# TensorE's order in the dense part of a graph network: constants' product, next transposes, wait, other products

## The chip, the cores and the metric

The kernel runs on one core of a Trainium2 chip. The metric is the device time of one execution in microseconds (us). The core has a matrix engine (TensorE, PE in the profile), a vector engine (VectorE, DVE), an activation engine (ScalarE, ACT), a general engine (GpSimd, POOL) and DMA queues. Each engine takes its own instructions in the order in which they are written, and waits for others by semaphores.

## What is computed

The reference is a graph convolution network over 50,000 nodes with 128 features and 12,500 edges. It takes one convolution, four evaluations of a residual function with two convolutions each (a Runge-Kutta step), a last convolution and a layer norm:

```python
def f(z):
    z1 = _l2norm(_gcn_conv(z, Wf1, bf1, src, dst, dinv))
    return _gcn_conv(z1, Wf2, bf2, src, dst, dinv) + z
x = _l2norm(_gcn_conv(node_embedding, W1, b1, src, dst, dinv))
k1 = f(x)
k2 = f(x + 0.5 * k1)
k3 = f(x + 0.5 * k2)
k4 = f(x + k3)
x = x + (k1 + 2.0 * k2 + 2.0 * k3 + k4) / 6.0
return _gcn_conv(x, W2, b2, src, dst, dinv)        # then layernorm(input + this)
```

Most nodes have no edge of their own. The kernel first computes every node as if it had none (the dense part, whose work is matrix products, row norms and scalings), and then repairs the nodes that edges reach (the edge part).

## The kernel before

**Tiles and lanes.** The dense part cuts the nodes into 40 iterations of 5 lanes; a lane holds 256 rows as 2 groups of 128. Each lane goes through six steps (0 to 5): step 0 is the first product (`w1`), step 1 the second (`a1w`), steps 2 to 4 the products with `nw1`, `nw2`, `nw` that accumulate into the same PSUM bank, and step 5 the output products (`gw` of the input rows, `fw` of the summed directions). Every engine runs the same loop over 30 positions per iteration (`SLOTS`), and the list `ORDER` (line 472) says which step of which lane stands at a position. Counted as (step, lane), positions 0 to 29 are:

```text
 0 to  4: (0,0) (5,1) (4,2) (2,3) (1,4)     5 to  9: (1,0) (0,1) (5,2) (3,3) (2,4)
10 to 14: (2,0) (1,1) (0,2) (4,3) (3,4)    15 to 19: (3,0) (2,1) (1,2) (5,3) (4,4)
20 to 24: (4,0) (3,1) (2,2) (0,3) (5,4)    25 to 29: (5,0) (4,1) (3,2) (1,3) (0,4)
```

A lane's next step comes 5 positions later, so its results have about four positions to come back to TensorE.

**One step of one lane.** The weights and data are split in a high and a low part, and a product is three matmuls (`three_products`, line 122). A step goes: TensorE transposes the lane's rows into a PSUM tile `TB` (line 134, four 128x128 transposes, two in step 0, none in step 1); ScalarE casts that to the high part (`HI` or `XH`, lines 659 and 657); VectorE subtracts to get the low part (`LO` or `XL`, lines 723 and 720); TensorE adds a matmul of constants (a bias row against `ones_of`, 512 columns: lines 610, 616, 622, 629) and the three-part products (line 127) in the lane's bank `MB`; VectorE makes `U` of it (lines 734 and 740), or in step 5 the result `R` (lines 747 and 752); ScalarE squares and sums `U` (line 674) and takes a root (678); VectorE inverts it to the scale `S` (762 and 768); GpSimd scales `U` to the next direction `WO` or `WE` (line 836), which the lane's next transposes read, and keeps the sum `WS` (845, 849; in step 4 VectorE does, line 774). Step 5 also has a variance (786 to 794) on VectorE and a final scaling `Y` on ScalarE (696).

**The order of each engine.** It is written out by hand, by offsets to the position k. TensorE: transposes of slot k+1, then all products of slot k. ScalarE: high part of k+1, squares of k-1, then what belongs to k-2 and the `Y` of k-4. VectorE: `U` or `R` of k-1, low part of k+1, variance of k-1, scale of k-2, shifts of k-3. GpSimd: direction and sum of k-2. SyncE issues the stores of results and the loads of `xt`.

**Extra work on GpSimd.** In iterations 1 to 10 (`set_rows`) it also issues two indirect DMAs at every second position and some copies, in 11 to 20 (`get_rows`) one; in the rest nothing.

**Where TensorE waits.** In `transposes`, for the direction of the slot (`w_done`, `ws_done`, `x_in`). In `products`, for the low part of the slot (`low`, or `squared` in step 1) ahead of its first instruction, which is the constants' matmul. In step 5 the six `gw` matmuls read `XH` and `XL`, which were made in step 0 of the same lane; only the twelve `fw` matmuls read `HI` and `LO` of step 5.

Of the kernel before, what the change touches and what calls it, by code (L numbers as in the profile page):

```python
# [5 lines left out]
def bass_gnn_rk4_resnorm(  # L6
# [34 lines left out]
    H = W1.shape[1]  # L41
# [3 lines left out]
    G = 2  # L45
# [44 lines left out]
    with ctx:  # L90
        def sb(name, shape, dt, c=ctx):
            return c.enter_context(nc.sbuf_tensor(name, shape, dt))

        def pb(name, shape, dt, c=ctx):
            return c.enter_context(nc.psum_tensor(name, shape, dt))
# [4 lines left out]
        w1 = [sb(f"w1_{p}", [P, H], fp32r) for p in ("hi", "lo")]  # L100
        a1w = [sb(f"a1w_{p}", [P, H], fp32r) for p in ("hi", "lo")]
# [20 lines left out]
        def three_products(out_, high_, low_, weight, blocks, start, stop=True, resumed=False):  # L122

            terms = [(part, w_, b) for b in range(blocks)
                     for part, w_ in ((low_, weight[0]), (high_, weight[1]), (high_, weight[0]))]
            for m, (part, w_, b) in enumerate(terms):
                mm = nc.tensor.matmul(out_, part(b), w_[:, b, :] if blocks > 1 else w_[:, :],  # L127
                                      start=start and m == 0, stop=stop and m == len(terms) - 1,
                                      skip_group_check=resumed)
            return mm  # L130

        def transpose(out_, in_):

            return nc.tensor.transpose(out_, in_, ident[:, :])  # L134

        def wait(eng, s_, value):

            if not isinstance(value, int) or value > 0:
                eng.wait_ge(s_, value)
# [13 lines left out]
        bias_y = sb("bias_y", [P, G, H], fp32r, dense)  # L153
        bias_r = sb("bias_r", [P, G, H], fp32r, dense)
        bias_d = sb("bias_d", [P, G, H], fp32r, dense)
        bias_p = sb("bias_p", [P, 2, G, D], fp32r, dense)
        ones_of = [sb(f"ones_of{n}", [P, P], fp32r, dense) for n in range(3)]
# [4 lines left out]
        with ExitStack() as c:  # L162
# [25 lines left out]
            start = sb("start", [ET, P], fp32, c)  # L188
# [213 lines left out]
        with ExitStack() as c:  # L402
# [3 lines left out]
            XH = [sb(f"XH{l}", [P, G, P], fp32r, c) for l in range(LANES)]  # L406
            XL = [sb(f"XL{l}", [P, G, P], fp32r, c) for l in range(LANES)]
# [29 lines left out]
            MB = [pb(f"MB{l}", [P, G * H], fp32, c) for l in range(LANES)]  # L437

            def lane_sems(name):
                return [sem(f"{name}{l}", c) for l in range(LANES)]  # L440
# [10 lines left out]
            low = lane_sems("low")  # L451
            squared = lane_sems("squared")
# [3 lines left out]
            res_done = lane_sems("res_done")  # L456
# [17 lines left out]
            def slot(i, k):  # L474


                ahead, k = divmod(k, SLOTS)
                s, l, earlier = ORDER[k]
                n = (i, ahead - earlier)
                if isinstance(i, int):  # L480
                    n = (i + ahead - earlier, 0)
                    if not 0 <= n[0] < (ITERS if l == 0 else ITERS - 1):
                        return None
                return s, l, n

            def turn(k):

                return TB[k % TURN]

            def count(n, per_tile, m):  # L490


                i, distance = n
                return i * per_tile + (distance * per_tile + m)

            def passes(eng, position, unrolled_end=2):

                def iteration(i):
                    for k in range(SLOTS):
                        position(i, k)  # L500

                iteration(0)
                iteration(1)
                with eng.Fori(2, ITERS + 1 - unrolled_end) as i:
                    iteration(i)
                for i in range(ITERS + 1 - unrolled_end, ITERS + 1):
                    iteration(i)
# [71 lines left out]
            @block.tensor  # L579
            def _(pe):  # L580
                def transposes(i, k):
                    if slot(i, k) is None:
                        return
                    s, l, n = slot(i, k)
                    if s == 1:
                        return
                    if s == 0:
                        pe.wait_ge(x_in[l], count(n, 16, 16))
                        for g in range(G):
                            mm = transpose(turn(k)[:, g * P:(g + 1) * P], xt[:, l, g, 0:D])  # L590
                    else:
                        if s == 5:
                            pe.wait_ge(ws_done[l], count(n, 3, 3))
                        else:
                            pe.wait_ge(w_done[l], count(n, 3, s - 1))
                        of = (WO, WE, WO, WS)[s - 2][l]
                        for g in range(G):
                            for b in range(KB):
                                mm = transpose(turn(k)[:, (b * G + g) * P:(b * G + g + 1) * P], of[:, g, b * P:(b + 1) * P])
                    mm.then_inc(transposed[l], 1)  # L600

                def products(i, k):
                    if slot(i, k) is None:
                        return
                    s, l, n = slot(i, k)
                    flat = "p g h -> p (g h)"
                    if s == 0:
                        pe.wait_ge(low[l], count(n, 5, 1))
                        wait(pe, res_done[l], count(n, 2, 0))
                        nc.tensor.matmul(MB[l][:, :], ones_of[0][:, :], bias_y[:, :, :].rearrange(flat), start=True, stop=False)  # L610
                        for g in range(G):
                            mm = three_products(MB[l][:, g * H:(g + 1) * H], lambda b: XH[l][:, g, :], lambda b: XL[l][:, g, :],
                                                w1, 1, False, g == G - 1)
                    elif s == 1:
                        pe.wait_ge(squared[l], count(n, 5, 1))
                        nc.tensor.matmul(MB[l][:, :], ones_of[0][:, :], bias_r[:, :, :].rearrange(flat), start=True, stop=False)
                        for g in range(G):
                            mm = three_products(MB[l][:, g * H:(g + 1) * H], lambda b: XH[l][:, g, :], lambda b: XL[l][:, g, :],
                                                a1w, 1, False, g == G - 1)
                    elif s < 5:  # L620
                        pe.wait_ge(low[l], count(n, 5, s))
                        nc.tensor.matmul(MB[l][:, :], ones_of[s - 2][:, :], bias_d[:, :, :].rearrange(flat), start=s == 2, stop=False,  # L622
                                         skip_group_check=s > 2)
                        for g in range(G):
                            mm = three_products(MB[l][:, g * H:(g + 1) * H], lambda b: HI[l][:, b, g, :],
                                                lambda b: LO[l][:, b, g, :], (nw1, nw2, nw)[s - 2], KB, False, g == G - 1, s > 2)
                    else:
                        pe.wait_ge(low[l], count(n, 5, 5))
                        nc.tensor.matmul(MB[l][:, :], ones_of[0][:, :], bias_p[:, :, :, :].rearrange("p a g d -> p (a g d)"),
                                         start=True, stop=False)  # L630
                        for g in range(G):
                            three_products(MB[l][:, (G + g) * D:(G + g + 1) * D], lambda b: XH[l][:, g, :],
                                           lambda b: XL[l][:, g, :], gw, 1, False, False)
                        for g in range(G):
                            mm = three_products(MB[l][:, g * D:(g + 1) * D], lambda b: HI[l][:, b, g, :],
                                                lambda b: LO[l][:, b, g, :], fw, KB, False, g == G - 1)
                    mm.then_inc(product[l], 1)

                def position(i, k):
                    if isinstance(i, int) and (i, k) == (0, 0):  # L640
                        transposes(0, 0)
                    transposes(i, k + 1)
                    products(i, k)

                passes(pe, position)

            @block.scalar
# [1087 lines left out]
```

## Time and profile before

| | |
|---|---|
| time, median of 3 runs | 5043.62 us (5041.65 to 5053.26) |
| the profiled execution | 5039.01 us, of which the span is 5037.4 us |
| busy in the span | PE 81%, PE weight loads 70%, DVE 68%, ACT 58%, POOL 57% |
| granted clock of TensorE, mean | 0.941 |
| dense part | its full iterations run from 109 to 2,716 us of the span |

In the profile a row of the timeline gives the start in us from the span's start, the duration in us, the engine, the line, the operation with output and inputs, a count, and in square brackets how long the engine had been idle and which instruction released it. Matmuls are pipelined: the duration of one is longer than the distance to the next start, so distances are read from the starts. Granted clock 1.00 is 2.4 GHz.

### The profile page before, as it was taken

The page shows a single profiled execution, that of the slowest core. Times are in us where ns is not written, and L with a number is a line of the kernel's source. Part 1 is how long each engine was busy: PE and PEld are TensorE (multiplying, and loading weights), DVE is VectorE, ACT ScalarE, POOL GpSimd, SP SyncE. Part 2 cuts the span into 40 slices and gives each one's busy share as a digit, 9 for nine tenths or more (in the row PEclk, how much of TensorE's full clock was granted, in tenths as well). Part 3 has the DMA queues.
Part 4 walks back from the last instruction along what each step waited for, and adds up shares of the span by engine and source line. Part 5 has one row for each costly group of instructions (what it writes and reads, how often), then busy time and mean ns, then how long its engine had stood idle before and what let it go on. Part 6 is the DMA issues. An engine that isn't in the chain of part 4 may idle for free. (4 is left out here: it accounts for less than half of the span.)

```text
span 5037.4 us, 105596 instructions
## 1 busy us (share of the span) xinstructions
PE 4088.9 (81%) x26399; PEld 3502.9 (70%) x26399; DVE 3423.4 (68%) x10495; ACT 2921.4 (58%) x10370; POOL 2877.3 (57%) x2822
## 2 busy tenths in 40 slices
PE   5888888888888888888898576767879788776887
PEld 4777777777788888888888465654765674565476
DVE  5667676777777777777777466873774684687376
ACT  2555555666666666666666255555666786555633
POOL 2777767555554443444444276545647656676677
PEclk8999999999999999999999688789999999898999
DMA  1444443322222222222222333445556666675633
GB/s 58 115 121 123 114 122 111 115 106 106 103 107 107 108 108 108 107 108 105 109 109 108 108 66 76 134 132 175 169 150 198 215 208 181 202 220 170 191 102 88
DMA packets 550294, 650.02 MB, mean 129 GB/s; under 512 B 65784, under 2 KB 414795, under 8 KB 550058
## 3 DMA queue, kind: packets, MB, share of 16 engines
q1 hardware_dynamic: 489066, 504.73, 29.5%
q0 software_dynamic: 61120, 144.14, 12.1%
q8 instruction: 33, 0.54, 0.0%
q14 instruction: 75, 0.61, 0.0%
HBM read 253.89 MB, written 395.56 MB: 129 GB/s over the span
## 5 line engine op out<-in xcount | busy, mean ns | idle before, releaser
L674 ACT ACTIVATE square<-U 128x256 f32<-128x256 f32 x1568 | 639.9, 410 | 488.5 <-DVE U L740 385.3
L836 POOL TENSOR_TENSOR WO<-U,S 128x512 f32<-128x512 f32 x392 | 407.2, 1042 | 876.3 <-DVE S L768 796.6
L1265 PE MATMUL AB<-GA,SM 128*128 128x256 f32 (+1 forms) x2000 | 615.7, 392 | 267.1 <-DMA GA<-table_w,src_row 95.0
L723 DVE TENSOR_TENSOR LO<-TB,HI 128x512 fp32r<-128x512 f32 x784 | 540.9, 690 | 407.8 <-ACT HI L659 401.1
L1270 PE MATMUL AB<-CR,M 128*128 128x256 f32 (+1 forms) x2000 | 651.6, 409 | 189.7 <-ACT CR L1367 183.9
L659 ACT CAST HI<-TB 128x512 fp32r<-128x512 f32 x784 | 452.5, 577 | 567.2 <-PE TB L134 566.9
L1201 POOL DMA_INDIRECT GA<-table_w,src_row x600 | 586.3, 977 | 322.7 <-issue 155.1
L127 PE MATMUL MB<-nw_hi,LO 128*128 128x256 f32 x2352 | 673.4, 286 | 0.0
L127 PE MATMUL MB<-nw_lo,HI 128*128 128x256 f32 x2352 | 673.1, 286 | 0.0
L127 PE MATMUL MB<-nw_hi,HI 128*128 128x256 f32 x2352 | 672.3, 286 | 0.0
L1270 PEld LDWEIGHTS AB<-CR,M 128*128 128x128 f32 x2000 | 338.4, 201 | 402.6 <-ACT CR L1367 385.5
L1265 PEld LDWEIGHTS AB<-GA,SM 128*128 128x128 f32 x2000 | 362.5, 206 | 356.3 <-issue 217.6
L1545 DVE TENSOR_TENSOR WB<-AB,ZT 128x512 f32<-128x512 f32 (+1 forms) x500 | 317.7, 635 | 412.7 <-ACT CR L1367 402.8
L1367 ACT COPY CR<-AB 1x256 f32<-1x256 f32 (+1 forms) x1000 | 332.6, 333 | 454.7 <-PE AB L1270 453.9
L127 PEld LDWEIGHTS MB<-nw_lo,HI 128*128 128x128 f32 x2352 | 454.2, 193 | 27.7
L740 DVE SCALAR_TENSOR_TENSOR U<-U,MB 128x512 f32<-128x512 f32 x588 | 401.1, 682 | 86.4 <-PE MB L127 80.5
L127 PEld LDWEIGHTS MB<-nw_hi,LO 128*128 128x128 f32 x2352 | 455.6, 194 | 0.0
L127 PEld LDWEIGHTS MB<-nw_hi,HI 128*128 128x128 f32 x2352 | 454.4, 193 | 0.0
L836 POOL TENSOR_TENSOR WE<-U,S 128x512 f32<-128x512 f32 x196 | 204.5, 1043 | 303.7 <-DVE S L768 302.9
L1393 ACT ACTIVATE WB<-UB,shrunk 128x256 f32<-128x256 f32 x400 | 200.2, 501 | 233.5 <-DVE UB L1609 233.2
L134 PE MATMUL TB<-ident,WO 128*128 128x128 f32 x1568 | 255.5, 287 | 55.6 <-POOL WO L836 54.3
L622 PE MATMUL MB<-bias_d,ones_of 128*128 128x512 f32 x588 | 283.4, 482 | 20.0 <-DVE LO L723 12.6
(311 smaller groups left out, 12330.0 us busy)
## 6 DMA issues: line engine op xcount, KB each, us to landing
table_w<-WO SPq DMA_DIRECT2D x390, 256.0 KB, 2.0
table_w<-ZT SPq DMA_DIRECT2D x300, 256.0 KB
B<-table_w SPq DMA_DIRECT2D x300, 256.0 KB, 4.2
table_w<-WE SPq DMA_DIRECT2D x195, 256.0 KB, 2.0
table_ws<-WS SPq DMA_DIRECT2D x195, 256.0 KB, 2.0
table_x<-xt SPq DMA_DIRECT2D x195, 132.0 KB, 1.8
table_ws<-ZT SPq DMA_DIRECT2D x100, 256.0 KB
xt<-in_x_dram SPq DMA_DIRECT2D x195, 128.0 KB, 2.3
```

The costliest lines, as they stand in the source:

```text
L127: mm = nc.tensor.matmul(out_, part(b), w_[:, b, :] if blocks > 1 else w_[:, :], start=start and m == 0, stop=stop and m == len(terms) - 1, ...
L622: nc.tensor.matmul(MB[l][:, :], ones_of[s - 2][:, :], bias_d[:, :, :].rearrange(flat), start=s == 2, stop=False, skip_group_check=s > 2)
L659: nc.scalar.copy(HI[l][:, :, :, :], turn(k)[:, :].rearrange("p (b g r) -> p b g r", b=KB, g=G)).then_inc(high[l], 1)
L674: sq = nc.scalar.activation(square[l][:, g, :], of, ACT.Square, scale=SHRINK_OF[s], accum_out=norm2[l][:, g:g + 1])
L723: nc.vector.tensor_tensor(LO[l][:, :, :, :], turn(k)[:, :].rearrange("p (b g r) -> p b g r", b=KB, g=G), HI[l][:, :, :, :].bitcast(fp32), ...
L740: nc.vector.scalar_tensor_tensor(out=U[l][:, :, :], in0=U1[l][:, :, :], scalar=(3.0, 7.0, 11.0)[s - 2], in1=MB[l][:, :].rearrange("p (g h) ...
L836: nc.gpsimd.tensor_tensor(to[:, :, :], of[:, :, :], S[l][:, :].unsqueeze(2).to_broadcast([P, G, H]), ALU.mult).then_inc(w_done[l], 1)
L1201: pool.indirect_dma_start(out=GA[r][:, g, 0:width(s)], out_offset=None, in_=table_, in_offset=bass.IndirectOffsetOnAxis(ap=rows_[:, u * G ...
L1265: nc.tensor.matmul(AB[v % 2][:, g, 0:w], SM[v % 2][:, g, :], GA[v][:, g, 0:w], start=True, stop=False)
L1270: nc.tensor.matmul(AB[p][:, g, 0:w], M0[p][:, g, :], CR[1 - g][:, 0:w], start=False, stop=True).then_inc(summed, 1)
L1367: nc.scalar.copy(CR[g][0:1, 0:w], AB[p][0:1, g, 0:w]).then_inc(carried, 1)
L1545: nc.vector.tensor_tensor(WB[r][:, :, 0:w], AB[p][:, :, 0:w], ZT[:, bass.ds(u * G, G), 0:w], ALU.add).then_inc(own_added, 1)
```

## The change

`products` is cut in two. The constants' matmul of slot k goes into a new function `constants`, which TensorE calls ahead of the transposes of slot k+1. It keeps the waits that guard the bank (`res_done` in step 0, `squared` in step 1). The wait for the low part stays in `products`, behind the next transposes, and now stands behind the constants' matmul. In step 5 it also moves behind the six `gw` matmuls, directly ahead of the twelve `fw` matmuls. No instruction of another engine changes, and TensorE's matmuls are the same in number and kind.

```diff
+                def constants(i, k):
+                    s, l, n = slot(i, k)
+                    if s == 0:
+                        wait(pe, res_done[l], count(n, 2, 0))
+                    elif s == 1:
+                        pe.wait_ge(squared[l], count(n, 5, 1))
+                    if 1 < s < 5:
+                        nc.tensor.matmul(MB[l][:, :], ones_of[s - 2][:, :], bias_d[:, :, :].rearrange("p g h -> p (g h)"),
+                                         start=s == 2, stop=False, skip_group_check=s > 2)
+                    elif s == 5:
+                        nc.tensor.matmul(MB[l][:, :], ones_of[0][:, :], bias_p[:, :, :, :].rearrange("p a g d -> p (a g d)"),
+                                         start=True, stop=False)
+                    else:
+                        nc.tensor.matmul(MB[l][:, :], ones_of[0][:, :], (bias_y, bias_r)[s][:, :, :].rearrange("p g h -> p (g h)"),
+                                         start=True, stop=False)
...
                     if s == 0:
                         pe.wait_ge(low[l], count(n, 5, 1))
-                        wait(pe, res_done[l], count(n, 2, 0))
-                        nc.tensor.matmul(MB[l][:, :], ones_of[0][:, :], bias_y[:, :, :].rearrange(flat), start=True, stop=False)
...
                     else:
-                        pe.wait_ge(low[l], count(n, 5, 5))
-                        nc.tensor.matmul(MB[l][:, :], ones_of[0][:, :], bias_p[:, :, :, :].rearrange("p a g d -> p (a g d)"),
-                                         start=True, stop=False)
                         for g in range(G):
                             three_products(MB[l][:, (G + g) * D:(G + g + 1) * D], lambda b: XH[l][:, g, :],
                                            lambda b: XL[l][:, g, :], gw, 1, False, False)
+                        pe.wait_ge(low[l], count(n, 5, 5))
                         for g in range(G):
                             mm = three_products(MB[l][:, g * D:(g + 1) * D], lambda b: HI[l][:, b, g, :],
                                                 lambda b: LO[l][:, b, g, :], fw, KB, False, g == G - 1)
...
                 def position(i, k):
                     if isinstance(i, int) and (i, k) == (0, 0):
                         transposes(0, 0)
+                    constants(i, k)
                     transposes(i, k + 1)
                     products(i, k)
```

## Rows read from the trace of the kernel before

**Rows 1.** The page's busy times: us, share of the span, instructions.

```profile
PE 4088.9 (81%) x26399; PEld 3502.9 (70%) x26399; DVE 3423.4 (68%) x10495; ACT 2921.4 (58%) x10370; POOL 2877.3 (57%) x2822
```

**Rows 2.** Windows, three stretches: length, busy and instructions by engine, clock, DMA.

```profile
109.20:884.50 775.30, 640.47 (x4500) 580.58 (x4500) 535.84 (x1600) 424.49 (x1652) 559.79 (x520) 0.94 0.43 118
884.50:1573.40 688.90, 608.86 (x4500) 547.16 (x4500) 498.79 (x1600) 424.49 (x1652) 382.69 (x370) 1.00 0.29 106
1573.40:2716.00 1142.60, 1023.34 (x7650) 927.21 (x7650) 846.86 (x2720) 723.41 (x2806) 479.82 (x425) 1.00 0.29 108
```

**Rows 3.** Waits of PE, third stretch: us in total, times, longest.

```profile
PE MB L610 <- DVE XL L720: 31.2, 51, 0.8
PE MB L629 <- DVE LO L723: 28.1, 51, 0.8
```

**Rows 4.** Timeline around position 1 (step 5, lane 1) of one iteration.

```profile
1978.37 0.65 PE L134 MATMUL TB<-ident,WO 128*128 128x128 f32 x4 [0.37 <-POOL WO L836]
...
1979.53 0.50 PE L629 MATMUL MB<-bias_p,ones_of 128*128 128x512 f32 x1 [0.50 <-DVE LO L723]
...
1979.86 0.22 PE L127 MATMUL MB<-gw_hi,XL 128*128 128x128 f32 x1
...
1980.17 1.04 POOL L836 TENSOR_TENSOR WO<-U,S 128x512 f32<-128x512 f32 x1 [0.50 <-DVE S L768]
...
1980.48 0.27 PE L127 MATMUL MB<-fw_hi,LO 128*128 128x128 f32 x1
...
1981.82 0.62 PE L134 MATMUL TB<-ident,WO 128*128 128x128 f32 x4
...
1982.48 0.59 ACT L659 CAST HI<-TB 128x512 fp32r<-128x512 f32 x1 [1.32 <-PE TB L134]
...
1983.10 0.69 DVE L723 TENSOR_TENSOR LO<-TB,HI 128x512 fp32r<-128x512 f32 x1
```

**Rows 5.** Timeline of PE: a constants' matmul right behind other products.

```profile
1511.74 0.41 PE L622 MATMUL MB<-bias_d,ones_of 128*128 128x512 f32 x1
1511.99 0.29 PE L127 MATMUL MB<-nw_hi,LO 128*128 128x256 f32 x1
```

**Rows 6.** Timeline around positions 7, 18 and 24 of the same iteration.

```profile
1991.96 0.69 DVE L723 TENSOR_TENSOR LO<-TB,HI 128x512 fp32r<-128x512 f32 x1 [0.87 <-ACT HI L659]
...
1992.71 0.50 PE L629 MATMUL MB<-bias_p,ones_of 128*128 128x512 f32 x1 [0.41 <-DVE LO L723]
...
1993.18 1.04 POOL L836 TENSOR_TENSOR WO<-U,S 128x512 f32<-128x512 f32 x1 [0.25 <-issue]
...
1995.01 0.62 PE L134 MATMUL TB<-ident,WO 128*128 128x128 f32 x4
...
2015.75 0.50 PE L629 MATMUL MB<-bias_p,ones_of 128*128 128x512 f32 x1
...
2018.05 0.62 PE L134 MATMUL TB<-ident,WO 128*128 128x128 f32 x4
...
2030.32 0.50 PE L629 MATMUL MB<-bias_p,ones_of 128*128 128x512 f32 x1 [0.75 <-DVE LO L723]
...
2030.89 1.04 POOL L836 TENSOR_TENSOR WO<-U,S 128x512 f32<-128x512 f32 x1 [8.00 <-DVE S L768]
...
2032.62 0.62 PE L134 MATMUL TB<-ident,WO 128*128 128x128 f32 x4
```

**Rows 7.** Timeline, second stretch, the directions ahead of position 9's transposes.

```profile
1246.28 2.04 POOL L836 TENSOR_TENSOR WO<-U,S 128x512 f32<-128x512 f32 x2
...
1247.38 0.66 PE L134 MATMUL TB<-ident,WO 128*128 128x128 f32 x4
```

**Rows 8.** Timeline of PE, first stretch, behind a long idle time.

```profile
531.40 0.89 PE L134 MATMUL TB<-ident,WE 128*128 128x128 f32 x4 [2.06 <-POOL WE L836]
...
532.51 0.41 PE L127 MATMUL MB<-nw_hi,LO 128*128 128x256 f32 x1
532.73 0.41 PE L127 MATMUL MB<-nw_lo,HI 128*128 128x256 f32 x1
```

More of the change, by code:

```diff
@@ L600, in transposes @@
                     mm.then_inc(transposed[l], 1)
+                def constants(i, k):
+                    if slot(i, k) is None:
+                        return
+                    s, l, n = slot(i, k)
[12 more added lines that the diff above has]
+                                         start=True, stop=False)
                 def products(i, k):
@@ L605, in products @@
                     s, l, n = slot(i, k)
-                    flat = "p g h -> p (g h)"
                     if s == 0:
                         pe.wait_ge(low[l], count(n, 5, 1))
-                        wait(pe, res_done[l], count(n, 2, 0))
-                        nc.tensor.matmul(MB[l][:, :], ones_of[0][:, :], bias_y[:, :, :].rearrange(flat), start=True, stop=False)
+                    if s < 2:
                         for g in range(G):
                             mm = three_products(MB[l][:, g * H:(g + 1) * H], lambda b: XH[l][:, g, :], lambda b: XL[l][:, g, :],
[L613 to L619, printed above, removed]
+                                                (w1, a1w)[s], 1, False, g == G - 1)
                     elif s < 5:
                         pe.wait_ge(low[l], count(n, 5, s))
-                        nc.tensor.matmul(MB[l][:, :], ones_of[s - 2][:, :], bias_d[:, :, :].rearrange(flat), start=s == 2, stop=False,
-                                         skip_group_check=s > 2)
                         for g in range(G):
```

## The prediction, made before the changed kernel was run

> **What bounds the kernel now.** I read the page first: TensorE is the busiest engine, 4088.9 us of 5037.4, and no engine is full [rows 1]. The change touches only the dense part, so next I cut that part into windows. An iteration has 450 matmuls (30 of constants, 90 transposes, 330 others), so the counts say 10, 10 and 17 iterations, of 775.30/10 = 77.5, 68.9 and 1142.60/17 = 67.2 us [rows 2]. The three stretches differ by GpSimd's extra work. In the third TensorE is busy 1023.34/17 = 60.2 us of 67.2; 7.0 us per iteration are idle. The view of TensorE's waits names them: among the largest are the low parts of step 0 (31.2 us) and of step 5 (28.1 us in 51 waits over 17 iterations, three each) [rows 3].
>
> An idle engine is not yet a bound, so I followed one iteration back on the timeline, at every instruction to the later of its two predecessors: the one on its engine, or the one that it waits for. At position 1 the low part releases TensorE at 1979.53; TensorE does constants, `gw` and `fw` and goes on to the transposes of position 3 at 1981.82; ScalarE casts at 1982.48 after 1.32 us idle, VectorE starts the low part at 1983.10 [rows 4]. From there the chain goes on in VectorE's queue (variance, scale, `U`), through ScalarE's squares, root and `Y`, to the cast and the low part of position 7 at 1991.96, which VectorE starts after 0.87 us idle [rows 6]. The same figure repeats at 7, 18 and 24. In between, the chain passes TensorE by transposes alone (position 16, released by GpSimd, and 22) and once by the products of position 10. So a loop of small waits through all engines sets the 67.2 us, not TensorE. In the third stretch the chain enters TensorE four times at the low part of a step 5 and leaves it each time by the transposes two positions on. In the second it does so at 1, 7 and 24, in the first at 1 and 24; the rest of the loop there is GpSimd's queue with its indirect DMAs.
>
> **What moving the constants does alone.** Before, TensorE's order was: transposes k+1, wait k, constants k, others k, transposes k+2. Now: constants k, transposes k+1, wait k, others k, constants k+1, transposes k+2. A path that enters at the wait of k and leaves by the transposes of k+2 loses constants k and gains constants k+1. One that enters by transposes and leaves by transposes holds as many constants as before. Only a path that leaves by the end of the products is shorter, by one constants' matmul. In a stream that is 1511.99 - 1511.74 = 0.25 us [rows 5]; behind a wait 1979.86 - 1979.53 = 0.33 [rows 4]. Since the chain leaves by transposes at nearly every pass, this part is worth about nothing. The 0.08 between 0.33 and 0.25 is the restart of TensorE after idling. Between 0 and 0.08 can be saved for each of 4 x 17 + 3 x 10 + 2 x 10 = 118 passes, so 0 to 9 us; I take 0, since the first `fw` matmul must now restart in the same way.
>
> The Trainium skill (TensorE: Matmul & The Clock Gate, "Step-by-step: what each phase is for") says that TensorE pulls weight loads ahead of running matmuls while matmuls keep their order. By it the constants' weights load under the products before, but the `fw` weights are the low part itself, whose load can't run ahead; the restart is moved, not saved. With it the sum is what I take, without it 9 us less.
>
> **What the moved wait of step 5 does.** Here is the gain. The six `gw` matmuls take 1980.48 - 1979.86 = 0.62 us [rows 4] and no longer stand behind the low part. From the low part to the transposes of k+2 the path was 1981.82 - 1979.53 = 2.29 us [rows 4]. It is now twelve `fw` matmuls, 1981.82 - 1980.48 = 1.34, and the next constants, 0.25: 1.59 us, 0.70 less, if TensorE is through with `gw` when the low part lands and nothing else holds the transposes. Pass by pass:
> - Position 1: TensorE's transposes of position 2 start at 1978.37 and end by 1978.37 + 0.65 = 1979.02, so `gw` would end by 1979.64, and somewhat sooner since matmuls overlap: about when the low part lands (1979.53). The transposes of position 3 also need GpSimd's direction, which ends at 1980.17 + 1.04 = 1981.21 [rows 4]. So they start near 1981.27 and not 1981.12: 0.55 gained.
> - Position 7: 0.41 us idle, so `gw` would end near the low part's landing. The direction ends at 1994.22, the transposes went at 1995.01 [rows 6]. With the 0.06 from release to start: 0.68 to 0.73; I take 0.65.
> - Position 18: the constants went with no idle [rows 6]. TensorE's own queue is as late as the low part. `gw` then still takes its 0.62; only what stood as slack is won. I take 0.2, bounds 0 and 0.4.
> - Position 24: 0.75 us idle; the direction ends at 2031.93, the transposes went at 2032.62 [rows 6]: 0.63.
>
> That makes 2.0 us per iteration in the third stretch, 17 x 2.0 = 34. It also asks whether something else is late next on the way. At each joint I compared the two predecessors: behind the transposes of these four passes the cast's other predecessor, ScalarE's queue, is done earlier than what is gained, 1.32 us at position 1 [rows 4]. VectorE's queue does arrive with the cast, but with `R`, which itself comes from the end of the same products and gains at least as much.
>
> In the second stretch position 7 gains nothing: GpSimd makes two directions back to back from 1246.28. The first, which the transposes of position 9 need, ends half way, near 1246.28 + 2.04/2 = 1247.30, and they start at 1247.38 [rows 7]. There 0.55 + 0.63 = 1.2 us, 12 us in 10 iterations. In the first stretch the same two passes, 12 us. GpSimd's work follows from a scale that the same chain feeds, so the gain passes through it. The bounds for the two stretches together are 0 (GpSimd's queue takes it all up) and 40 (2.0 each).
>
> **The sum.** 34 + 12 + 12 = 58 us off the profiled execution's 5039.01, so 4981. The median of the runs lies 4.6 us above that execution: 4986 us. Nothing is added: no DMA is moved, the guards of the bank (`res_done`, `squared`) were signalled some positions before, and each bank's last reader is done before the slot's own transposes are released, so the constants' matmul finds no new wait. Behind it stand only transposes that in most positions follow idle time.
>
> **The rivals.** (a) The gain stops at GpSimd. The transposes of position k+2 wait for directions whose slack is 0.6 to 0.8 us in the third stretch and about 0 in the second [rows 4, 6, 7]. If these are a loop of their own, what is won comes back as waits for `WO` and `WE`. Then only position 18 and the one exit by products at position 10 are left, about 0.4 x 17 = 7 us: 5037. Against it: GpSimd is busy only 479.82 of 1142.60 us in the third stretch and waits for scales that come from the chain [rows 2].
>
> (b) Slower: the transposes come late. They now stand behind 0.25 us of constants. Where the product ahead of them doesn't start sooner, the cast, the low part and the next product all move by that. It decides if TensorE's first matmul after a wait takes as long to get going as constants and restart together did, which no row of before shows. Six transposes lie on the loop in the third stretch, about four in the others: (6 x 17 + 4 x 20) x 0.25 = 45 us: 5089.
>
> (c) The clock helps too. In the first stretch TensorE idles 2.06 us and then runs at 1.2 GHz: 256 columns in 532.73 - 532.51 = 0.22 us [rows 8]. A granted clock of 0.94 [rows 2] means (1 - 0.94)/0.5 = 12% of 775.30 us, 93 us, at that level, in which 46 us of TensorE's time are lost. If shorter idle times kept the clock up, and a third of that lay on the loop, 15 us more would go: 4971. But a gap of 2.06 us loses 0.25 only, so I doubt it.
>
> **How the numbers follow.** Forecast 0.67, (a) 0.14, (b) 0.06, (c) 0.13. The forecast is 4986 with bounds from its terms: at the low end 2.5 us per iteration in the third stretch, most of the 40 in the others, the 9 us of restarts: 5044 - 42 - 35 - 9 = 4958, with (c) some 8 less: 4950. At the upper end half of the sum, 5015; (a) and (b) lie mostly above 5020 and make the fifth left out. A difference of 0.3%, 15 us, is about what a measurement of this kernel can tell from none. Faster by more than that holds for the forecast, (c) and a little of (a): 0.82; within it 0.12; slower 0.06.
>
> **What would show it.** In the third stretch the window should give about 65.2 us per iteration. The wait for `LO` should move from the constants (line 629 before) to the first `fw` matmul, and shrink; the waits for `XL` in step 0 should stay near their size, since constants are only moved ahead of the idle time. At position 1 the distance from the low part's landing to the transposes of position 3 should be 1.6 to 1.8 us. More of TensorE's idle time should be ahead of transposes, released by `WO` and `WE`. If the period of the third stretch stays at 67, (a) is right; if waits of ScalarE for `TB` lengthen, (b). The prediction is wrong if another joint than those checked has less slack than 0.5 us, or if the first two stretches, which I checked less closely, give more than the passes counted.

## The result, and the profile after

The changed kernel takes 4993.93 us (median of 4 runs, 4987.68 to 5007.39) against 5043.31 us (4 runs) for the one before; the ratio is 0.9907, 95% interval 0.9893 to 0.9922. It is 49 us faster, where 58 were forecast (4986 us). The profiled execution of the changed kernel took 4997.95 us, 41 less than that of before.

The page of the changed kernel, busy times, which answer to [rows 1]: TensorE's share is unchanged, since both its work and the span became less.

```profile
PE 4068.9 (81%) x26399; PEld 3457.2 (69%) x26399; DVE 3430.2 (69%) x10495; ACT 2919.3 (58%) x10370; POOL 2882.0 (58%) x2822
```

The windows of the same three stretches, cut at the constants' matmul of position 0 as in [rows 2] (columns: length; busy and count of PE, PEld, DVE, ACT, POOL; clock; DMA share; GB/s):

```profile
105.40:873.20 767.80, 636.31 (x4503) 572.99 (x4501) 528.28 (x1602) 422.72 (x1649) 560.17 (x520) 0.94 0.43 119
873.20:1557.70 684.50, 605.24 (x4502) 535.12 (x4501) 504.15 (x1601) 422.98 (x1651) 383.61 (x370) 1.00 0.30 107
1557.70:2677.60 1119.90, 1017.77 (x7653) 908.25 (x7652) 856.95 (x2721) 721.05 (x2806) 481.17 (x425) 1.00 0.30 110
```

Divided by 10, 10 and 17 iterations, and with the forecast beside it:

| us per iteration | before | after | gained | forecast |
|---|---|---|---|---|
| first stretch | 77.5 | 76.8 | 0.7 | 1.2 |
| second | 68.9 | 68.5 | 0.4 | 1.2 |
| third | 67.2 | 65.9 | 1.3 | 2.0 |

So 7.5 + 4.4 + 22.7 = 34.6 us of the 41.1 that the span lost. The rest lies at the two ends: the first full iteration begins 3.8 us earlier (105.4 against 109.2), and what follows the third stretch is 2.7 us shorter (2318.7 against 2321.4).

TensorE's waits in the third stretch (us, times, longest), beside [rows 3]; the last line is one of the kernel before:

```profile
PE MB L127 <- DVE XL L727: 30.1, 51, 0.8
PE TB L134 <- POOL WO L843: 23.1, 51, 0.7
...
PE MB L127 <- DVE LO L730: 11.5, 17, 0.7
...
PE TB L134 <- POOL WO L836: 19.3, 51, 0.5
```

The wait for the low part of step 0 kept its size, 30.1 us against 31.2. The wait for `LO` went from 28.1 us in 51 waits to 11.5 in 17: of three per iteration one is left, at position 24. TensorE waits a little more for GpSimd's directions `WO` ahead of transposes, 23.1 us in 51 waits where it was 19.3.

The timeline at position 1 of the changed kernel, as in [rows 4]:

```profile
2153.51 0.39 PE L614 MATMUL MB<-bias_p,ones_of 128*128 128x512 f32 x1
...
2154.36 0.66 PE L134 MATMUL TB<-ident,WO 128*128 128x128 f32 x4 [0.46 <-POOL WO L843]
...
2154.76 0.69 DVE L730 TENSOR_TENSOR LO<-TB,HI 128x512 fp32r<-128x512 f32 x1 [1.85 <-ACT HI L666]
2154.77 0.31 PE L127 MATMUL MB<-gw_hi,XL 128*128 128x128 f32 x1
...
2156.15 1.04 POOL L843 TENSOR_TENSOR WO<-U,S 128x512 f32<-128x512 f32 x1 [0.48 <-DVE S L775]
...
2157.25 0.66 PE L134 MATMUL TB<-ident,WO 128*128 128x128 f32 x4
```

TensorE does the constants, waits 0.46 us for the direction, and does transposes, `gw` and `fw` with no idle time between them. From the end of the low part, 2154.76 + 0.69 = 2155.45, to the transposes of position 3 it is now 1.80 us; before it was 2.35, the 2.29 of the prediction and 0.06 from the end of the low part to the constants' start. The transposes start 0.06 us after GpSimd's direction ends (2156.15 + 1.04 = 2157.19), which was the cap that the forecast named.

The same distance at positions 7, 18 and 24, from the starts of these transposes and the ends of the low parts (2168.12, 2190.28, 2139.01):

```profile
2140.74 0.65 PE L134 MATMUL TB<-ident,WO 128*128 128x128 f32 x4
...
2169.86 0.60 PE L134 MATMUL TB<-ident,WO 128*128 128x128 f32 x4
...
2192.37 0.60 PE L134 MATMUL TB<-ident,WO 128*128 128x128 f32 x4
```

1.74, 2.09 and 1.73 us. Against 2.35 the four passes (positions 1, 7, 18, 24) gained 0.55, 0.61, 0.26 and 0.62: 2.04 us, forecast 2.03. Yet the iteration gained 1.3. **Something gave 0.7 us back.** Comparing the iteration piece by piece, position 3 to 9 takes 12.61 us where it took 13.19 [rows 4, 6], 9 to 20 takes 22.51 where it took 23.04, 20 to 26 takes 2140.74 + 65.88 - 2192.37 = 14.25 where it took 14.57, but 26 to 3 takes 2157.25 - 2140.74 = 16.51 where it took 67.22 - 50.80 = 16.42. So the pieces gained 0.58, 0.53, 0.32 and -0.09. The piece from 9 to 20 gained 0.27 more than its pass at 18: it holds the one exit by products (position 10), and there the constants' place counts. This piece takes 22.8 us with the constants alone and 22.7 with the wait alone (the first and third experiment), against 23.04 before and 22.51 with both. The last piece and the one ahead of it gained less than their passes, and in both one small instruction of VectorE stands out. The timeline of the changed kernel behind position 24:

```profile
2143.12 1.28 POOL L852 TENSOR_TENSOR WS<-WO,WE 128x512 f32<-128x512 f32 x1
...
2143.57 0.85 DVE L801 TENSOR_SCALAR var<-mv 128x2 f32<-128x2 f32 x1
```

and behind position 18:

```profile
2194.61 1.29 POOL L852 TENSOR_TENSOR WS<-WO,WE 128x512 f32<-128x512 f32 x1
...
2195.15 0.78 DVE L801 TENSOR_SCALAR var<-mv 128x2 f32<-128x2 f32 x1
```

The add of epsilon to the variance, on 128x2 elements, ends at 2144.42 and 2195.93, each 0.02 or 0.03 us behind the end of GpSimd's sum (2144.40 and 2195.90). Its usual time is 0.17. In the kernel before, the same two adds:

```profile
2020.85 0.48 DVE L794 TENSOR_SCALAR var<-mv 128x2 f32<-128x2 f32 x1
...
2035.42 0.24 DVE L794 TENSOR_SCALAR var<-mv 128x2 f32<-128x2 f32 x1
```

They took 0.48 and 0.24. The change moved the add forward into GpSimd's sum, and 0.30 + 0.61 = 0.91 us more is spent under it. It is the same in all 17 iterations of the third stretch: two of the five adds take 0.77 to 0.87 us each, where they took 0.24 to 0.26 and 0.47 to 0.49. The account closes to about 0.06 us: 2.04 from the passes and 0.27 from position 10, less 0.91, is 1.40, and 1.34 was measured. The Trainium skill (SBUF — State Buffer, "SBUF: two separate sides") says that VectorE and GpSimd share a pair of ports as an exclusive lock, taken by a VectorE operation in a two-port mode, or with two inputs in SBUF where GpSimd's operation reads SBUF. The trace agrees: in both kernels all 34 adds of the third stretch that take longer than usual end 0.01 to 0.04 us behind an instruction of GpSimd. Which forms are held is tested below.

### The profile page after: what moved, and what is told of

Same layout as the page of the kernel before. It is cut to its first block and busy times, and to the rows that moved or that the text cites. A ratio compares the mean times of both kernels' runs of the same rounds, so it can differ in the third digit from the quotient of the medians.

```text
span 4996.3 us, 105442 instructions
## 1 busy us (share of the span) xinstructions
PE 4068.9 (81%) x26399; PEld 3457.2 (69%) x26399; DVE 3430.2 (69%) x10495; ACT 2919.3 (58%) x10370; POOL 2882.0 (58%) x2822
## 5 line engine op out<-in xcount | busy, mean ns | idle before, releaser
L127 PE MATMUL MB<-nw_hi,LO 128*128 128x256 f32 x2352 | 719.3, 306 | 33.1 <-DVE LO L730 26.5
L1214 POOL TENSOR_SCALAR M<-seg_bc 1x256 f32<-1x256 uint8 x200 | 176.0, 880 | 206.6 <-PE AB L1277 205.7
```

## The experiments

Theory A: the gain comes from `gw` no longer standing behind the low part; the moved constants alone are worth about nothing. Rival B: the constants fill idle time. Theory C: the part that is missing was lost in VectorE's add under GpSimd's sum. Rival D: another queue is late at the same joints.

The kernel before was run again beside each group of experiments. The ratios are to its median there: 5036.49 us for the first four runs that were planned (the constants alone, the wait alone, the two without the add) and 5039.32 us for the others.

### The constants alone

Against the changed kernel:

```diff
+                        pe.wait_ge(low[l], count(n, 5, 5))     # step 5, ahead of gw again
                         for g in range(G):
                             three_products(MB[l][:, (G + g) * D:(G + g + 1) * D], ...
-                        pe.wait_ge(low[l], count(n, 5, 5))
```

> The constants' matmul goes ahead of the next transposes as in the change, but step 5 waits for the low part ahead of its gw matmuls, as before. Theory A (the gain comes from the gw matmuls that no longer stand behind the low part; the constants alone only shorten the one exit by products at position 10): third stretch 66.9 to 67.2 us per iteration (67.2 before), median 5030 to 5045 us. Rival B (the gain comes from constants that fill idle time, 0.25 us at each of several waits): third stretch near 66 us, median near 5000 us.

Measured: 5070.85 us, ratio 1.007 (1.0053 to 1.0087). The kernel is **slower**, which neither side expected. The windows of the third stretch and of two of its iterations show why:

```profile
1588.50:2746.80 1158.30, 1047.43 (x7652) 930.57 (x7651) 845.12 (x2722) 721.26 (x2806) 480.65 (x425) 0.98 0.29 106
1655.60:1722.60 67.00, 60.23 (x452) 53.34 (x451) 49.56 (x161) 42.32 (x166) 28.28 (x25) 1.00 0.30 108
1924.80:1995.90 71.10, 64.62 (x453) 58.01 (x451) 49.90 (x162) 42.57 (x167) 28.26 (x25) 0.93 0.28 102
```

Iterations at full clock take 67.06 us, within theory A's 66.9 to 67.2. But in 9 of 17 the granted clock falls to half, as nowhere in the third stretch before, and they take 68.0 to 68.2 (six) or 71.1 (three). The second stretch is disturbed too (699.30 us at clock 0.98, against 688.90). The timeline of a 71.1 us iteration around position 24, where the clock falls, and of the next iteration (68.1 us), in which it falls again at position 1:

```profile
1978.14 0.40 PE L614 MATMUL MB<-bias_p,ones_of 128*128 128x512 f32 x1
...
1978.72 0.66 PE L134 MATMUL TB<-ident,WS 128*128 128x128 f32 x4 [0.19 <-DVE WS L781]
...
1980.13 0.33 PE L127 MATMUL MB<-gw_hi,XL 128*128 128x128 f32 x1 [0.76 <-DVE LO L730]
...
1981.76 0.42 PE L127 MATMUL MB<-fw_hi,HI 128*128 128x128 f32 x1
...
1981.98 0.42 PE L127 MATMUL MB<-fw_hi,LO 128*128 128x128 f32 x1
...
1982.62 0.73 PE L614 MATMUL MB<-bias_p,ones_of 128*128 128x512 f32 x1
...
1997.73 0.39 PE L127 MATMUL MB<-w_hi,XL 128*128 128x256 f32 x1 [0.74 <-DVE XL L727]
...
1999.39 0.66 PE L134 MATMUL TB<-ident,WO 128*128 128x128 f32 x4 [0.46 <-POOL WO L843]
...
2000.54 0.33 PE L127 MATMUL MB<-gw_hi,XL 128*128 128x128 f32 x1 [0.49 <-DVE LO L730]
...
2002.32 0.42 PE L127 MATMUL MB<-fw_hi,LO 128*128 128x128 f32 x1
```

TensorE idles 0.19 us, does four transposes, idles 0.76, and 1.6 us later 128 columns take 1981.98 - 1981.76 = 0.22 us from start to start instead of 0.11. So it is in the three longest iterations. In the other six the fall comes at position 1, behind 0.74, 0.46 and 0.49 us of idle time. The same idle times stand in the iterations at full clock, and nearly the same in the kernel before; what is new is that the constants' matmul stands ahead of them and not behind. That this is the cause was only argued from this trace, so the next kernel puts it to the test.

### The same, with more work for TensorE

Against the kernel with the constants moved alone, one redundant constants' matmul in every step 5:

```diff
                     elif s == 5:
+                        nc.tensor.matmul(MB[l][:, :], ones_of[0][:, :], bias_p...rearrange("p a g d -> p (a g d)"), start=True, stop=True)
                         nc.tensor.matmul(MB[l][:, :], ones_of[0][:, :], bias_p...rearrange("p a g d -> p (a g d)"), start=True, stop=False)
```

> The kernel with the constants moved alone (median 5070.85; 8 stretches at half clock in the third stretch), with step 5's constants' matmul issued twice in a row: 0.25 us more work for TensorE five times per iteration, ahead of transposes that mostly wait anyway. Theory G (its loss came from the clock, which fell behind position 24's idle times with only transposes between; undisturbed iterations took 67.06): with more work there the clock falls less often, fewer than 8 such stretches, third stretch 67.1 to 67.6 per iteration, median 5035 to 5060 us. Rival H (the later transposes themselves cost the time, or more work ahead of them costs more): 68.2 or above, median 5075 us or more.

Measured: 5046.57 us, ratio 1.0007 (0.9995 to 1.0018), with a third stretch at full clock:

```profile
1580.70:2724.10 1143.40, 1043.58 (x7738) 918.54 (x7736) 843.51 (x2722) 721.05 (x2807) 480.75 (x425) 1.00 0.29 108
```

1143.40/17 = 67.26 us in every iteration. Five redundant matmuls per iteration made the kernel 0.6% **faster** than without them (1.0007/1.007). So the loss of the third stretch was the clock's, not that of later transposes (rival b of the prediction): the transposes still stand behind constants here, behind two such matmuls in step 5, and that costs 0.2 us per iteration (67.26 against 67.06). The extra matmuls stand at position 1 as well as at 24, so this run doesn't tell which of the idle times matter. The expectation spoke of position 24 and of 8 stretches at half clock; the trace has 9, of which six begin at position 1.

### The wait alone

Against the kernel before:

```diff
-                        pe.wait_ge(low[l], count(n, 5, 5))
                         nc.tensor.matmul(MB[l][:, :], ones_of[0][:, :], bias_p...
                         for g in range(G):
                             three_products(MB[l][:, (G + g) * D:(G + g + 1) * D], ...
+                        pe.wait_ge(low[l], count(n, 5, 5))
```

> The kernel before with one edit: in step 5 the wait for the low part stands behind the constants and the gw matmuls, ahead of fw. Everything else keeps its old order. Theory A: nearly all of the gain, third stretch 66.0 to 66.3 us per iteration (65.87 with the whole change), median 4995 to 5008 us. Rival B: little of it, third stretch 66.8 or more, median above 5025 us.

Measured: 5008.48 us, ratio 0.9937 (0.9921 to 0.9954). Its third stretch:

```profile
1568.50:2691.40 1122.90, 1017.50 (x7650) 928.93 (x7650) 862.69 (x2721) 723.02 (x2807) 480.53 (x425) 1.00 0.30 109
```

1122.90/17 = 66.05 us per iteration, and 68.44 in the second stretch, as with the whole change. One moved line brings 1.16 of the 1.34 us; the constants add 0.18. At full clock theory A holds and rival B falls. (The median lies 0.5 us above the range that was expected.)

The whole kernel says less for the wait: its median gains 28 us here, against 49 with the whole change. The first stretch, where the clock falls often, takes 774.8 us with the wait alone, against 775.3 before and 767.8 with both. So what the change gained there came only with the constants in their new place, and not by the passes of the forecast, as far as one profile of each kernel shows (single iterations there vary by up to 4 us).

### Without the add on VectorE

The same edit in the changed kernel and in the kernel before:

```diff
-                        nc.vector.tensor_scalar_add(var[l][:, :], mv[l][:, :, 1], EPS_LN).then_inc(stats_done[l], 1)
...
-                        nc.scalar.activation(dev[l][:, :], var[l][:, :], ACT.Sqrt).then_inc(root_done[l], 1)
+                        nc.scalar.activation(dev[l][:, :], mv[l][:, :, 1], ACT.Sqrt, bias=eps_ln[:, 0:1]).then_inc(root_done[l], 1)
```

> The changed kernel without VectorE's add of epsilon to the variance (128x2): ScalarE's square root takes epsilon as its bias. Theory C (with the change this add falls into GpSimd's sums at positions 24 and 18, lasts until they end, 0.85 and 0.78 us instead of 0.17, and lies on the loop; in the first stretch up to 2.6 us behind GpSimd's slot_xr): third stretch 64.5 to 64.9 us per iteration, second about 0.6 less, median 4945 to 4970 us. Rival D (another queue is as late at these joints, or the next VectorE instruction is held in its place): third stretch stays at 65.6 or above, median 4980 to 4995 us.

> The same edit (no add of epsilon on VectorE) in the kernel before. Theory C: there the add is stretched less, 0.48 us at position 18 and once per iteration of the first stretch by up to 2.6 us, so third stretch 66.8 to 67.0 us per iteration (67.2), first stretch 1 to 2.4 us less per iteration, median 5010 to 5030 us; the change is then worth about 65 us between the two kernels without the add, against 49 with it. Rival D: the two differ by 49 us as before.

Measured: 4920.98 us for the changed kernel without the add, ratio 0.9768 (0.9752 to 0.9785) to the kernel before, and 4989.31 us, 0.9903 (0.9887 to 0.992), for the kernel before without it. The three windows of the former, then those of the latter:

```profile
105.40:856.20 750.80, 627.10 (x4502) 563.87 (x4501) 511.26 (x1551) 428.32 (x1648) 558.24 (x519) 0.95 0.43 121
856.20:1528.10 671.90, 602.08 (x4502) 535.46 (x4501) 485.01 (x1551) 427.29 (x1652) 384.04 (x372) 1.00 0.31 110
1528.10:2613.00 1084.90, 1013.24 (x7653) 909.71 (x7651) 823.92 (x2637) 727.92 (x2807) 479.82 (x425) 1.00 0.31 113
```

```profile
107.70:869.70 762.00, 633.18 (x4500) 578.49 (x4500) 506.37 (x1552) 429.73 (x1652) 559.49 (x520) 0.95 0.43 120
869.70:1554.20 684.50, 605.02 (x4501) 546.27 (x4501) 486.68 (x1551) 428.91 (x1653) 382.81 (x370) 1.00 0.30 107
1554.20:2673.90 1119.70, 1017.89 (x7650) 927.43 (x7650) 825.60 (x2636) 730.84 (x2807) 479.94 (x425) 1.00 0.30 110
```

| us per iteration | before, no add | changed, no add | the change is worth | forecast |
|---|---|---|---|---|
| first stretch | 76.2 | 75.1 | 1.1 | 1.2 |
| second | 68.45 | 67.2 | 1.3 | 1.2 |
| third | 65.9 | 63.8 | 2.05 | 2.0 |

With the add gone from both, the change is worth 4989.31 - 4920.98 = 68 us, and per stretch about what was forecast. In the second and third stretch theory C holds and rival D falls. The sizes were off, and both medians lie below their ranges: in the third stretch the add cost 2.1 us per iteration in the changed kernel and 1.35 in the kernel before (expected 1.0 to 1.4, and 0.2 to 0.4). Of that, the time for which the adds were held is 1.30 and 0.38 us per iteration (their durations less 0.17 each). The difference between the two, 0.92, is what the change gave back. The rest, some 0.8 and 1.0 us, would be the instruction and its hand-over on the loop; that is argued, since no run took away the holding alone.

In the first stretch theory C does not explain what is missing. The adds are held 3.4 us per iteration in the changed kernel, and they were held 4.0 before. And without the add the next small instruction is held in its place, as rival D had it, once in each of the 10 iterations, here in the changed kernel:

```profile
551.13 2.92 POOL L889 TENSOR_TENSOR slot_xr<-slot_x,b_bc 128x1280 f32<-128x1280 f32 x1
...
551.35 2.72 DVE L810 SCALAR_TENSOR_TENSOR shift<-mv,SL 128x2 f32<-128x2 f32 x1
```

Its usual time is 0.16.

### The add in a form with two inputs

Against the changed kernel:

```diff
-                        nc.vector.tensor_scalar_add(var[l][:, :], mv[l][:, :, 1], EPS_LN).then_inc(stats_done[l], 1)
+                        nc.vector.scalar_tensor_tensor(out=var[l][:, :], in0=mv[l][:, :, 1], scalar=1.0, in1=eps_ln[:, :],
+                                                       op0=ALU.mult, op1=ALU.add).then_inc(stats_done[l], 1)
```

> The changed kernel with the add of epsilon written as a scalar_tensor_tensor (times 1.0, plus a constant tile): same 128x2 size, two inputs in SBUF instead of one. Theory C1 (only the one-input form with a scalar takes what GpSimd holds): the add is never longer than 0.2 us, third stretch 65.0 to 65.3 us per iteration (65.88), median about 4965 us. Theory C2 (two SBUF inputs are held in the same way): up to 0.85 us again, third stretch 65.7 to 66.0, median 4985 to 5000 us.

Measured: 4986.82 us, ratio 0.9889 (0.9866 to 0.9912), third stretch 1119.20/17 = 65.83 us per iteration. The summary of this instruction in the third stretch (durations in ns):

```profile
L802 DVE SCALAR_TENSOR_TENSOR var<-mv,eps_ln x85: 160/163/848, 1561.0 to 2667.3; 128x2 f32<-128x2 f32 x85
```

It is held as long as the other form, up to 848 ns: C2 holds. A small reduction and a reciprocal are not held. In the kernel without the add they run inside GpSimd's sum at their usual length:

```profile
2018.25 1.29 POOL L851 TENSOR_TENSOR WS<-WO,WE 128x512 f32<-128x512 f32 x1
...
2018.67 0.12 DVE L770 TENSOR_REDUCE clamped<-root 128x2 f32<-128x4 f32 x1
2018.83 0.17 DVE L776 RECIPROCAL S<-clamped 128x2 f32<-128x2 f32 x1
```

So it is the operation's form that decides, and not its size. The Trainium skill (SBUF — State Buffer, "SBUF: two separate sides") has it so for two inputs in SBUF, and the trace agrees with 848 ns here and 2.72 us for `shift` above. That a `TENSOR_SCALAR` of 128x2 is held as well is what the rows of 0.85 and 0.78 us show.

### `gw` ahead of the transposes too

Against the changed kernel without the add:

```diff
                     elif s == 5:
                         nc.tensor.matmul(MB[l][:, :], ones_of[0][:, :], bias_p...                  # in constants
+                        for g in range(G):
+                            three_products(MB[l][:, (G + g) * D:(G + g + 1) * D], ..., gw, 1, False, False)
...
                     else:                                                                          # in products
-                        for g in range(G):
-                            three_products(MB[l][:, (G + g) * D:(G + g + 1) * D], ..., gw, 1, False, False)
                         pe.wait_ge(low[l], count(n, 5, 5))
```

> The changed kernel without VectorE's add of epsilon, and in step 5 the six gw matmuls too ahead of the next slot's transposes. In the trace of the changed kernel the transposes of positions 2 and 8 wait for GpSimd's direction with TensorE idle 0.5 to 0.6 us, then gw (0.7 us) delays fw by about 0.1 us only. Theory E (the loop now enters TensorE by those transposes and gw behind them): 0.1 to 0.3 us less per iteration than without this move (63.81 in the third stretch), so 63.5 to 63.7, median 4905 to 4920 us. Rival F (the low part is as late, nothing is won, and where the direction is early the transposes come later): 63.8 to 64.3, median 4920 to 4940 us.

Measured: 4939.63 us, ratio 0.9801 (0.9777 to 0.9826), 19 us more than the 4920.98 without this move. The two were run at different times and their intervals just overlap, but the windows are clear: third stretch 1095.70/17 = 64.45 us against 63.8, second 68.2 against 67.2. The waits of TensorE there:

```profile
PE MB L127 <- DVE LO L731: 32.9, 68, 0.5
PE MB L127 <- DVE XL L728: 25.6, 34, 0.8
```

Before this move that kernel had no wait for `LO` among the largest; now there are 68, four per iteration. Transposes that come 0.7 us later make the cast and the low part late. Theory E falls, and rival F holds with a loss larger than it allowed (64.3).

### The wait alone, without the add

> The kernel before with step 5's wait behind the constants and gw, and without the add of epsilon. Theory A with C: 66.05 less the 2.07 that the add cost in the changed kernel, so 63.9 to 64.2 us per iteration in the third stretch, median 4920 to 4945 us. Rival (the constants' place matters once the add is gone): 64.5 or more, median above 4950 us.

Its edits are those of the two sections above together. Measured: 4963.05 us, ratio 0.9853 (0.9824 to 0.9882). The third stretch is 1088.10/17 = 64.01 us, as expected, but the median is not:

```profile
109.10:885.40 776.30, 653.67 (x4501) 602.65 (x4501) 511.92 (x1552) 431.66 (x1653) 559.72 (x520) 0.91 0.42 117
...
1561.30:2649.40 1088.10, 1013.54 (x7650) 929.87 (x7650) 827.20 (x2636) 730.91 (x2807) 480.15 (x425) 1.00 0.31 113
```

In the first stretch the clock is 0.91 and an iteration takes 77.6 us, 2.5 more than with the whole change at 0.95. The constants' place is worth 0.2 us per iteration at full clock and up to 2.5 where the clock falls. And the wait alone makes this stretch longer here, 776.3 us against 762.0 in the kernel before without the add. The stretch was profiled once for each kernel, but the clock of the whole execution says the same in all four runs of each: 0.933 to 0.937 here, 0.943 to 0.946 with the constants moved. Why this order has the lower clock was not tried.

## Why the prediction was right, and where it was off

The median fell where it was forecast, within 8 us, and the four passes were right one by one, but that the total came so near is partly luck. The dense part gave 34.6 us and not 58. Another 6.5 us came from the two ends, which the forecast did not count. The last 8 us lie in which executions were profiled: before, the profiled one was 4.3 us below the median of the result, with the change it was 4.0 above.

- **What bounds the kernel: right.** A loop through all engines, entered at the low part of step 5 and left by transposes. The waits named moved as forecast. This is shown for the second and third stretch; in the first the wait alone gained nothing (774.8 against 775.3 us).
- **The constants alone: right at full clock, incomplete.** 67.06 us against 67.2, "about nothing". The small term that was put at nothing is the exit by products at position 10, which the prediction names: 0.16 to 0.19 us per iteration in three pairs of runs (67.22 and 67.06, 66.05 and 65.88, 64.01 and 63.82). The forecast did not see that taking this matmul from behind an idle time can cost the clock: alone it made the kernel 0.7% slower. In the whole change `gw` stands in its place, and the clock stays at 1.00 in the second and third stretch.
- **The restart of 0.08 us: right.** It is moved, not saved. The first `fw` matmul of position 24 has its next start 0.17 us later in the changed kernel, where 0.11 is usual. The first product of a step 0 takes it likewise: 1940.12 - 1939.90 = 0.22 us to the next start, where 0.12 is usual, in the timeline of the kernel with the constants alone:

```profile
1939.90 0.39 PE L127 MATMUL MB<-w_hi,XL 128*128 128x256 f32 x1 [0.76 <-DVE XL L727]
...
1940.12 0.28 PE L127 MATMUL MB<-w_lo,XH 128*128 128x256 f32 x1
...
1940.24 0.28 PE L127 MATMUL MB<-w_hi,XH 128*128 128x256 f32 x1
```

- **The moved wait of step 5: right, pass by pass.** 0.55, 0.61, 0.26 and 0.62 us, forecast 0.55, 0.65, 0.2 and 0.63.
- **The sum: 34 + 12 + 12 came out as 23 + 4 + 7.** The step that failed is "whether something else is late next on the way"; the prediction's own sign of being wrong, a joint that was not checked and has less slack than 0.5 us, came true. I compared when instructions may start, at each joint, and took their durations as fixed. The add's duration was not: it depends on what GpSimd does at that time, and the row of 0.48 us at position 18 was in the trace of before. Held adds took 1.30 us per iteration of the third stretch instead of 0.38, and 1.14 instead of 0.24 in the second. Without the add the forecast's numbers come out, 2.05, 1.3 and 1.1 us, though not each for the forecast's reason: of the 2.05, the wait brought 1.85 (65.86 to 64.01, forecast 2.03) and the constants 0.19 (forecast 0). In the first stretch the profiles show no gain from the wait alone, with or without the add. So the 1.1 us that agree with the forecast's 1.2 there are luck, and what brought them stays open beyond the higher clock.
- **Rivals.** (a), that GpSimd's directions take up the gain, did not come about, though they capped position 1 as said. (b), later transposes, is not seen in the change but is real when they come 0.7 us later. (c), the clock: 0.94 in the first stretch before and after, no gain over before. The order does bear on the clock there: without the add it was 0.91 with the wait alone, and 0.95 with the constants moved too.

## What to carry to other kernels

Put a wait directly ahead of the first instruction that needs it. Look through every group of instructions behind a wait for those that don't need it, above all on the engine through which the loop passes. Check the granted clock of each stretch when an order changes: a matmul of 0.25 us taken from behind an idle time cost 0.7% here. When a queue is shifted, check not only who is late next, but also which short instructions of VectorE will fall into long ones of GpSimd; moving such an add into another engine's bias gave as much as the change itself, 47 us in the kernel before (5036.49 against 4989.31) and about 1.4% (0.9768/0.9907), 70 us, in the changed one. The add's hold can move to the next instruction of such a form, as `shift` shows. The best version measured is the change together with that: 4920.98 us, 2.3% below the kernel before.

## What the runs showed of the hardware

- A VectorE instruction on 128x2 elements, as `TENSOR_SCALAR` or as `SCALAR_TENSOR_TENSOR` with two inputs in SBUF, is held until a running `TENSOR_TENSOR` of GpSimd ends: 0.85 us instead of 0.17 in the third stretch, and 2.51 us behind a GpSimd operation of 2.97 us in the first. A `TENSOR_REDUCE` and a `RECIPROCAL` of that size are not (0.12 and 0.17 us). The time held is part of the recorded duration, so the instruction looks slow and not waiting. A row of each from the changed kernel:

```profile
559.51 2.97 POOL L890 TENSOR_TENSOR slot_xr<-slot_x,b_bc 128x1280 f32<-128x1280 f32 x1
559.99 2.51 DVE L801 TENSOR_SCALAR var<-mv 128x2 f32<-128x2 f32 x1
```

- TensorE's clock fell to half in 9 of 17 iterations of the kernel with the constants moved alone, with no idle time there above 0.8 us: three times behind 0.19 and 0.76 us with four transposes between them, six times behind 0.74, 0.46 and 0.49. It fell in none with one 512-column matmul more ahead of the transposes of each step 5, nor with the constants behind the waits as in the kernel before. Five redundant matmuls per iteration took the ratio to the kernel before from 1.007 to 1.0007.
